# A two-layer block on eight cores: expert weights in full fp32 with gate and up product on the two row halves, table applied before the up product, new order of the convolution part

### What does this kernel compute?

```python
# x: (32, 16, 16, 64), fp32; all products are fp32
x = x + conv_part(ln_c(x), conv_w1, conv_b1, conv_w2, conv_b2)
#   conv_part: covariance of an image's 64 rows, Newton-Schulz square root (5 steps),
#   mean over a row, two centre taps of a 3x3 convolution (ReLU, sigmoid), gate on x
t = x.reshape(32, 256, 64)
z = ln_t(t)
probs = softmax(z @ gate_w + gate_b)               # 16 experts
top_probs, top_idx = top_k(probs, 2); top_probs /= top_probs.sum(-1)
dispatch = sum(one_hot(top_idx, 16) * top_probs)   # (tokens, 16)
hidden = silu(z @ w1[e]) * (z @ w2[e])             # w1, w2: 16 x 64 x 128
out = t + sum_e dispatch[:, e] * (hidden @ w3[e])  # w3: 16 x 128 x 64
```

### What was edited?

The weights w1 and w2 are loaded once, in fp32, one on each half of the partitions, behind the small convolution weights; nothing is split into high and low parts any more, neither weights, gate weights nor tokens. The tokens lie twice, on both halves of the partitions, and each expert's gate product uses one half of TensorE's rows and its up product the other. Steps 0 to 3 use the tokens as they are, and GpSimd multiplies their results by the table; from step 4 on GpSimd multiplies the tokens by the table ahead of the up product, and the down products add up in PSUM. The buffers are three deep for both products. The convolution part has more, smaller stages in a new order, the warming products are fewer and smaller, and the last step is projected straight to tokens x channels, with the residual added by TensorE.

```diff
-LAST_STEPS = 3
 NEWTON = 3
-W_PARTS = 4
-W_EXPERTS = E // W_PARTS
-DISPATCH_PARTS = ((slice(0, 1), slice(1, 3), slice(3, EP)),) * PAIRS
-LAST_BANKS = (6, 0, 1, 2)
-T_BUFS = 4
-G_BUFS = 4
+PLAIN = 4
+TRIPLE = 3
+G_BUFS = 6
+S_BUFS = 4
+XD_BUFS = 4
...
+WARM_AFTER = {("CONV2", 0): 1, ("POOLED", 1): 2, ("CONV1", 1): 1, ("CONV2", 1): 3}
...
-        w1_raw = sb("w1_raw", [P, E, HID])
-        w2_raw = sb("w2_raw", [P, E, HID])
-        w1h = sb("w1h", [P, E, HID], F32R)
-        w1l = sb("w1l", [P, E, HID], F32R)
-        w2h = sb("w2h", [P, E, HID], F32R)
-        w2l = sb("w2l", [P, E, HID], F32R)
+        w_in = sb("w_in", [P, EP, 2, HID])
...
-            for raw, w, arrived in ((w1_raw, ffn_w1, w1_in), (w2_raw, ffn_w2, w2_in)):
-                for h, part in enumerate(halves):
-                    sp.dma_start(raw[part, :, :], w.rearrange("e c h -> c e h")).then_inc(arrived[h], 16)
...
+            for two, part in enumerate(halves):
+                sp.dma_start(w_in[part, :, two, :], w1_v[two]).then_inc(w1_in[two], 16)
+                sp.dma_start(w_in[halves[1 - two], :, two, :], w2_v[two]).then_inc(w2_in[two], 16)
...
-                elif stage == "SPLIT":
-                    raw, high, low = ((w1_raw, w1h, w1l), (w2_raw, w2h, w2l))[c % 2]
-                    part = parts[c // 2]
-                    pool.wait_ge(w_rounded, c + 1)
-                    nc.gpsimd.tensor_tensor(low[:, part, :], raw[:, part, :], high[:, part, :].bitcast(F32), ALU.subtract).then_inc(w_split, 1)
...
+            def scale(n):
                 q, k = divmod(n, EP)
+                arrive(q, k)
+                m = scaled(n) - 1
+                if m >= XD_BUFS:
+                    pool.wait_ge(h2_made, 2 * (n - XD_BUFS + 1))
+                if n == EP:
+                    pool.wait_ge(xst_kept, 1)
+                nc.gpsimd.tensor_tensor(xd[:, m % XD_BUFS, :], xst[:, q, :], disp[:, q, k, :], ALU.mult).then_inc(xd_made, 1)
+            def weigh(n):
+                arrive(0, n)
+                pool.wait_ge(y_kept, n + 1)
+                nc.gpsimd.tensor_tensor(y_buf[:, n, :], y_buf[:, n, :], disp[:, 0, n, :], ALU.mult).then_inc(weighed, 1)
+            def add(n):
                 pool.wait_ge(weighed, n + 1)
-                if k == 1:
-                    nc.gpsimd.tensor_tensor(acc[:, q, :], t_buf[:, (n - 1) % T_BUFS, :], t_buf[:, n % T_BUFS, :], ALU.add).then_inc(accumulated, 1)
-                elif k > 1:
-                    pool.wait_ge(accumulated, q * (EP - 1) + k - 1)
-                    nc.gpsimd.tensor_tensor(acc[:, q, :], acc[:, q, :], t_buf[:, n % T_BUFS, :], ALU.add).then_inc(accumulated, 1)
+                if n > 1:
+                    pool.wait_ge(summed, n - 1)
+                nc.gpsimd.tensor_tensor(y_buf[:, 0, :], y_buf[:, 0, :], y_buf[:, n, :], ALU.add).then_inc(summed, 1)
...
-                elif stage == "HIGH":
-                    for i in range(2):
-                        act.wait_ge(token_normalised, 2 * c + i + 1)
-                        own = slice(i * J // 2, (i + 1) * J // 2)
-                        nc.scalar.activation(xhl[:, c, own, 0, :], tn[:, c, own, :], ACT.Copy).then_inc(high_made, 1)
...
-                elif stage == "ROUND":
-                    raw, high, arrived = ((w1_raw, w1h, w1_in), (w2_raw, w2h, w2_in))[c % 2]
-                    part = parts[c // 2]
-                    for h in range(2):
-                        act.wait_ge(arrived[h], 16)
-                    nc.scalar.activation(high[:, part, :], raw[:, part, :], ACT.Copy).then_inc(w_rounded, 1)
...
+            def keep_plain(n):
+                act.wait_ge(y_made, n + 1)
+                nc.scalar.activation(y_buf[:, n, :], plain_psum(n)[:, :], ACT.Copy).then_inc(y_kept, 1)
...
-            def split_gate():
-                for h in range(2):
-                    dve.wait_ge(gw_in[h], 16)
-                nc.vector.tensor_copy(gw_parts[:, 0, :], gw[:]).then_inc(gw_split, 1)
-                dve.wait_ge(gw_split, 1)
-                nc.vector.tensor_tensor(gw_parts[:, 1, :], gw[:], gw_parts[:, 0, :].bitcast(F32), ALU.subtract).then_inc(gw_split, 1)
...
+                elif stage.startswith("NORMALISE"):
+                    dve.wait_ge(rstd_made[c], k + 1)
+                    for j in range(ROW_PARTS[k].start, ROW_PARTS[k].stop):
+                        last = nc.vector.tensor_scalar(by_token(xn, c)[:, j, :], by_token(xs, c)[:, j, :], moments[:, c, j, 0:1], rstd[:, c, j:j + 1],
+                                                       ALU.subtract, ALU.mult)
+                    last.then_inc(normalised[c], 1)
...
-            def weigh(n):
-                q, k = divmod(n, EP)
-                for own, arrived in zip(DISPATCH_PARTS[q], disp_in[q]):
-                    if k == own.start:
-                        for e in range(2):
-                            dve.wait_ge(arrived[e], 16)
-                dve.wait_ge(y_made, n + 1)
-                if n >= T_BUFS:
-                    before, kb = divmod(n - T_BUFS, EP)
-                    dve.wait_ge(accumulated, before * (EP - 1) + max(1, kb))
-                nc.vector.tensor_tensor(t_buf[:, n % T_BUFS, :], ps_y[n % 2][:, :], disp[:, q, k, :], ALU.mult).then_inc(weighed, 1)
...
-            for n in range(STEPS - LAST_STEPS):
-                for stage, c in late:
-                    if LATE[stage] == n:
-                        stage_of(stage, c)
-                accumulate(n)
...
+            def warm(times):
+                for _ in range(times):
+                    pe.wait_ge(pooled_kept, 1)
+                    nc.tensor.matmul(bank[3][:, 0:P], w_in[:, 0, 0, :], w_in[:, 0, 1, :], start=True, stop=True)
...
             def expand(n):
                 q, k = divmod(n, EP)
-                if q == 0 and 2 * k % W_EXPERTS == 0:
-                    pe.wait_ge(w_split, 2 * (2 * k // W_EXPERTS + 1))
                 for e in range(2):
-                    if n:
-                        pe.wait_ge(silu_done, 2 * n + e - 1)
-                    nc.tensor.matmul(ps_h1[e][:, :], w1h[:, 2 * k + e, :], xst[:, q, :], start=True, stop=False)
-                    nc.tensor.matmul(ps_h1[e][:, :], w1l[:, 2 * k + e, :], xst[:, q, :], start=False, stop=True).then_inc(h1_made, 1)
-                if n in AT_DISPATCH:
-                    transpose_dispatch(AT_DISPATCH.index(n))
+                    done = 2 * n + e
+                    if done >= TRIPLE:
+                        pe.wait_ge(silu_done, done - TRIPLE + 1)
+                    nc.tensor.matmul(ps_h1[done % TRIPLE][:, :], w_in[halves[e], k, e, :], xst[halves[e], q, :], start=True, stop=True).then_inc(h1_made, 1)
+                    if done >= TRIPLE:
+                        pe.wait_ge(hidden_made, done - TRIPLE + 1)
+                    below = halves[1 - e]
+                    if n < PLAIN:
+                        nc.tensor.matmul(ps_h2[done % TRIPLE][:, :], w_in[below, k, e, :], xst[below, q, :], start=True, stop=True).then_inc(h2_made, 1)
+                    else:
+                        pe.wait_ge(xd_made, scaled(n))
+                        nc.tensor.matmul(ps_h2[done % TRIPLE][:, :], w_in[below, k, e, :], xd[below, (scaled(n) - 1) % XD_BUFS, :],
+                                         start=True, stop=True).then_inc(h2_made, 1)
+            def project_plain(n):
+                pe.wait_ge(hidden_made, 2 * n + 2)
+                if n in (1, 3):
+                    pe.wait_ge(y_kept, n)
+                else:
+                    pe.wait_ge(logits_kept, n // 2 + 1)
+                if n == 3:
+                    pe.wait_ge(dT_kept, PAIRS)
                 for e in range(2):
-                    if n:
-                        pe.wait_ge(hidden_made, 2 * n + e - 1)
-                    elif e:
-                        pe.wait_ge(logits_kept, 1)
-                    nc.tensor.matmul(ps_h2[e][:, :], w2h[:, 2 * k + e, :], xst[:, q, :], start=True, stop=False)
-                    nc.tensor.matmul(ps_h2[e][:, :], w2l[:, 2 * k + e, :], xst[:, q, :], start=False, stop=True).then_inc(h2_made, 1)
+                    last = nc.tensor.matmul(plain_psum(n)[halves[1 - e], :], w3[:, 2 * n + e, :], g_buf[:, n % G_BUFS, e, :], start=True, stop=True)
+                last.then_inc(y_made, 1)
             def project(n):
+                q, k = divmod(n, EP)
                 pe.wait_ge(hidden_made, 2 * n + 2)
-                if n >= 2:
-                    pe.wait_ge(weighed, n - 1)
-                elif n == 0:
-                    pe.wait_ge(tanh_made, PAIRS)
-                for e, part in enumerate(halves):
-                    last = nc.tensor.matmul(ps_y[n % 2][part, :], w3[:, 2 * (n % EP) + e, :], g_buf[:, n % G_BUFS, e, :], start=True, stop=True)
-                last.then_inc(y_made, 1)
-            def untranspose(q):
-                pe.wait_ge(accumulated, (q + 1) * (EP - 1))
-                pe.wait_ge(logits_kept, PAIRS)
+                if n == PLAIN:
+                    pe.wait_ge(y_kept, 2)
```

(230 more changed lines are left out.)

461 lines of the change are left out of this document (215 added, 246 removed), and 15 rows, old and new, of the table PLACES.

### Where does the old version spend its time?

One profiled execution on the slowest core, in us unless ns is written; L12 is line 12 of the kernel. 1 busy time (PEld: TensorE's weight loads), 2 busy tenths in 40 slices (PEclk: granted clock), 3 DMA queues, 4 the chain that ended last, 5 costly groups with the idle time before them and its releaser, 6 DMA issues.

```text
span 90.5 us, 1378 instructions; the slowest of 8 cores (88.3 to 90.5 us)
## 1 busy us (share of the span) xinstructions
PE 74.9 (83%) x403; PEld 48.7 (54%) x403; DVE 58.6 (65%) x194; ACT 31.2 (34%) x84; POOL 33.7 (37%) x59
## 2 busy tenths in 40 slices
PE   0049557284699999999999999999999999999980
PEld 0017145162685687738558556466385583763680
DVE  5687344049529459795865999919967656588530
ACT  6032160993130425156414406435044242440000
POOL 5146070799931500350000283550960460640000
PEclk9999999999999999999999999999999999999997
DMA  1699993191000000001399990021799800000101
GB/s 48 122 218 203 218 214 57 21 208 22 0 7 0 4 0 0 0 15 53 73 168 244 218 169 12 18 63 53 122 284 232 168 5 7 0 0 0 58 0 58
DMA packets 10135, 7.60 MB, mean 84 GB/s; under 512 B 3344, under 2 KB 8080, under 8 KB 10128
## 3 DMA queue, kind: packets, MB, share of 16 engines
q1 hardware_dynamic: 10128, 7.52, 40.1%
HBM read 7.19 MB, written 0.33 MB: 83 GB/s over the span
## 4 chain that ended last, share of the span: by engine, by line
PE 71%; DMA 12%; DVE 5%; SPq 4%; ACT 3%; issue 2%; ACTq 0%
PE bank L783 17%; DMA w_raw<-in_L_ffn_w 12%; PE bank L763 11%; PE bank L764 9%; PE bank L772 8%; PE bank L773 8%; PE bank L640 5%; PE bank L743 5%; PE bank L803 4%; SPq L262 3%; ACT w1h L403 2%; DVE gw_parts L449 1%; PE bank L723 1%; DVE gw_parts L447 1%; PE bank L733 1%
## 5 line engine op out<-in xcount | busy, mean ns | idle before, releaser
L587 DVE TENSOR_TENSOR g_buf<-s_buf,bank 128x512 f32<-128x512 f32 x32 | 20.6, 684 | 9.5 <-PE bank L773 5.4
L416 ACT ACTIVATE s_buf<-bank 128x512 f32<-128x512 f32 x32 | 17.7, 594 | 21.4 <-PE bank L764 19.3
L783 PE MATMUL bank<-g_buf,w 128*64 128x512 f32 x64 | 15.7, 606 | 0.2 <-DVE t_buf L600 0.2
L337 POOL TENSOR_TENSOR acc<-acc,t_buf 128x512 f32<-128x512 f32 x9 | 11.6, 1284 | 8.4 <-DVE t_buf L600 7.6
L763 PE MATMUL bank<-xst,w1h 128*128 128x512 f32 x32 | 14.4, 450 | 0.0
L764 PE MATMUL bank<-xst,w1l 128*128 128x512 f32 x32 | 13.4, 418 | 0.0
L772 PE MATMUL bank<-xst,w2h 128*128 128x512 f32 x32 | 13.2, 414 | 0.0
L773 PE MATMUL bank<-xst,w2l 128*128 128x512 f32 x32 | 13.1, 411 | 0.0
L600 DVE TENSOR_TENSOR t_buf<-bank,disp 128x512 f32<-128x512 f32 x16 | 10.7, 688 | 1.8 <-PE bank L783 1.4
L763 PEld LDWEIGHTS bank<-xst,w1h 128*128 128x128 f32 x32 | 6.6, 206 | 6.0 <-issue 4.9
L334 POOL TENSOR_TENSOR acc<-t_buf 128x512 f32<-128x512 f32 x2 | 2.6, 1283 | 14.7 <-DVE t_buf L600 14.7
(11 more groups left out here) (118 smaller groups left out, 100.3 us busy)
## 6 DMA issues: line engine op xcount, KB each, us to landing
disp<-dispatch SPq DMA_DIRECT2D x4, 640.0 KB, 10.2
w_raw<-in_L_ffn_w SPq DMA_DIRECT2D x4, 512.0 KB, 9.4
disp<-dispatch SPq DMA_DIRECT2D x4, 256.0 KB, 6.4
w<-in_L_ffn_w SPq DMA_DIRECT2D x1, 512.0 KB, 4.9
disp<-dispatch SPq DMA_DIRECT2D x4, 128.0 KB, 2.9
xs<-in_x SPq DMA_DIRECT2D x2, 128.0 KB, 2.8
out<-o_buf SPq DMA_DIRECT2D x2, 128.0 KB, 1.7
cw<-in_L_conv_w SPq DMA_DIRECT2D x4, 16.0 KB, 4.8
```

The costliest lines, as they stand in the source:

```text
L337: nc.gpsimd.tensor_tensor(acc[:, q, :], acc[:, q, :], t_buf[:, n % T_BUFS, :], ALU.add).then_inc(accumulated, 1)
L416: nc.scalar.activation(s_buf[:, e, :], ps_h1[e][:, :], ACT.Silu).then_inc(silu_done, 1)
L587: nc.vector.tensor_tensor(g_buf[:, n % G_BUFS, e, :], s_buf[:, e, :], ps_h2[e][:, :], ALU.mult).then_inc(hidden_made, 1)
L783: last = nc.tensor.matmul(ps_y[n % 2][part, :], w3[:, 2 * (n % EP) + e, :], g_buf[:, n % G_BUFS, e, :], start=True, stop=True)
```

### What were the times without the change?

| what | value |
|---|---|
| time of the kernel, median of three (92.29 to 93.11) | 92.52 us |
| span of the profiled execution, slowest core (cores: 88.3 to 90.5) | 90.5 us |
| PE busy | 74.9 us, 83% |
| PE weight load busy | 48.7 us, 54% |
| DVE busy | 58.6 us, 65% |
| ACT busy | 31.2 us, 34% |
| POOL busy | 33.7 us, 37% |
| mean granted TensorE clock, core 2 | 0.994 |
| chain that ended last | PE 71%, DMA 12%, DVE 5%, SPq 4%, ACT 3% |
| in that chain: DMA of w1 and w2 | 12% |
| start of the first expert product on PE, and of the first product with the table on DVE | 33.80 us, 44.45 us |
| mean of a GpSimd operation on 128x512 fp32 (sums of the steps) | 1284 ns |

### Did it help?

Change in run time: +3.4%.

| | before | after |
|---|---|---|
| time, median of four | 92.81 us | 96.63 us |
| range | 92.29 to 93.55 | 95.09 to 97.53 |
| median of the two executions used below | | 95.56 us (95.09 and 96.02) |
| span of the profiled execution, slowest core | 90.5 us | 94.2 us (run of 96.02 us) |
| spans of the eight cores | 88.3 to 90.5 us | 87.4 to 94.2 us |

The changed kernel is slower by 3.4%: the ratio of the times is 1.0337, with a 95% interval of 1.0226 to 1.0447. That is a loss of about 3.1 us.

What follows compares the result with a forecast made beforehand. TensorE was taken to bound the expert part, and a chain of small stages held up by loads and split work the front. 92.5 - 7.3 - 1.0 - 1.5 + 1.0 = 83.7 us, range 79.5 to 89.0.

Steps and rivals of the forecast that it cites:

- allowed 1.0 us: Before step 4: waiting for the routing table, and the three-deep ring, were taken to add 1.0 us.
- the first table's way with four steps of TensorE: Before step 4: 10.65 us to the table's first product plus 1.28 us scaling, together about as long as four steps.
- the forecast 8.3: Front part, before the first expert product: gains of 7.3 us from waits and 1.0 us from a shorter way.
- 25.5: Start of the first expert product: near 25.5 us, from 33.8 us before.
- 7.3 us for the waits: Front part: ScalarE's 3.55 and 3.00 us for weights and VectorE's 2 us gate split go; 7.3 us gained.
- 1.0 us for a shorter way to the first product: Front part: without fp32r token copies and separate centring, the way to the first product is about 1 us shorter.
- a step to stay at 2.9 us: Expert steps: overlapping fp32 pairs cost 1.94 us against 1.93 for eight fp32r products, so steps stay about 2.9 us.
- The feared way to 115 us: Expert steps: without row-half overlap each of sixteen costs another 1.94 us, near 115 us; slower by over 1%: chance 0.09.
- The tail: After the last down product: most of 2.61 us of last products and the last weighing overlap or vanish, some 1.5 us.

### Why was the prediction wrong?

The forecast was 83.7 us, a gain of 8.8 us on 92.5. Measured were 95.56 us, a loss of 3.4% or about 3.1 us (96.63 us by the median of all runs). Its direction was wrong, and one term of its sum did most of that.

**The main cause: the routing table moved in front of the up product, and TensorE stands for it.** The forecast saw that the table must now be there before step 4 and allowed 1.0 us. With the table left out of all up products (tokens used unscaled, both tables still loaded) the kernel took 87.92 us, 4.9% under the kernel before (ratio 0.9512, 0.9470 to 0.9553), so the placement costs 95.56 - 87.92 = 7.6 us. That term was 6.6 us too small. In the kernel before, the table was applied after the down product, and TensorE stood 0.2 us for it in all; now its load, and GpSimd's scaling behind it, come before the next product. The 7.6 us are measured against no table at all in these steps; the new step with the table applied behind the down product was not run.

**The forecast looked at one table only.** It compared the first table's way with four steps of TensorE. The second is the dearer one: with the table left out for the second pair alone the kernel took 89.66 us, 5.9 us less, and with the first pair's table left out too another 1.7 us less. On the slowest core steps 8 and 9 took 13.9 us instead of 5.5. The second table's write and load queue behind the first's: the write took 4.89 us on that core and 1.8 us once the first table's late part was not loaded. But that change alone gave only 3.2 us (92.32 us); the load of the table itself stayed long, 10.8 us from issue to landing for its largest part on the slowest core of that run, against 10.3 us on the same core before that change. That part is first needed at step 11, and on five of the eight cores of the changed kernel TensorE stood for it. The scaling work on GpSimd was at most a small part: with the second pair scaled by the first pair's table, which is already there, the kernel took 90.46 us, 0.8 us above the 89.66 without any scaling of that pair.

**The wait made the chip's cores unequal, and on some it cost the clock.** The cores spanned 87.4 to 94.2 us, against 88.3 to 90.5 before, and 83.9 to 85.9 without the table in the up products. The time is that of the slowest core. On core 3 TensorE idled half of 3.2 us and was then granted 0.54 of its clock over 11.2 us, near the 1.2 GHz level; four down products took 3.61 us instead of 1.87. By an estimate from these figures, 11.2 x (1 - 0.54) = 5.2 of the 13.9 - 5.5 = 8.4 us that this core lost there are the clock. Core 6, at full clock throughout, lost 5.8 us to waits in steps 8 to 11 and spanned 92.6 us, so on the whole kernel the clock adds only some 1.6 us to what the wait costs. In twelve executions of the two kernels without the table in the up products no core's mean clock was under 0.998.

**The front part gave 3.9 us of the forecast 8.3.** The direction held: with the splits and the wait for the weights gone, the first expert product started at 29.87 us, not at 33.80, but the forecast said 25.5. It took 7.3 us for the waits and 1.0 us for a shorter way to the first product. Pair 1's first convolution stage did come 6.25 us earlier. But the way from there to the first expert product became longer, not shorter: 5.46 us instead of 3.14, of which the gate logits are 0.9 us, turning and copying the tokens 0.8 and the warming products 0.6. So 1.0 us forecast as saved was 2.3 us lost.

The warming products were in the kernel before too, nine larger ones with 4.57 us in its chain of waits, and the forecast had no term for them. The changed kernel's seven stand in TensorE's order ahead of the pooled vector of pair 1 and the token transposes. Without them the kernel took 91.95 us, 3.6 us less, and the first expert product started at 27.17 us; with the table out of the up products too, taking them away turned 87.92 into 85.53 us, 2.4 us less. They bought no clock that shows: the second gate product took 0.85 us with and without them.

**The steps were costed about rightly.** The forecast took the row halves to overlap and a step to stay at 2.9 us. A pair of steps took 5.5 us, 5.80 before, and the way from the first expert product to the last pair of down products took 47.5 us both before and in the kernel without the table in its up products. The feared way to 115 us, row halves one after the other, did not occur. So full fp32 products on row halves cost nothing in the expert part; the 0.3 us that each regular pair of steps gained don't show in its whole, and where they went was not looked into.

**The tail was costed about rightly.** It gave 9.2 - 7.5 = 1.7 us; the forecast said 1.5.

On the slowest core the spans add up: 3.9 us earlier start, 1.7 us shorter tail, 9.3 us longer steps, 94.2 - 90.5 = 3.7 us. The forecast's error adds up too: it was 95.56 - 83.7 = 11.9 us, of which the table makes 6.6. Without the table in the up products and without the warming products the kernel took 85.53 us, 2.8 us above the 82.7 that the forecast gives without its 1.0 us for the table; the first expert product started at 28.22 us there on the slowest core, 2.7 us later than forecast.

### What carries over to other kernels?

When a value that arrives by a long way (logits, search, write, load) is moved from behind a product to in front of it, its latency moves from off the critical engine onto it; cost the arrival of every instance and every part of it, the second as well as the first, on the slowest core and behind what its queue still holds. An engine relieved by such a move pays only if it was the limit: VectorE had 12.7 us less work here, and the kernel was slower. Dummy products meant to keep an engine's clock up stand in its order like real ones, so time the real products behind them with and without them. A part that starts earlier isn't yet a gain: follow the way from it to the work that it is for.

### What did the runs show of the hardware that was not expected?

The first 3.7 us of dense expert products ran at half speed (0.85 us between gate products, 0.43 later), while the granted clock of that stretch, 29.80 to 33.50 us, reads 1.00; the durations are as at the lower level. This came with and without warming products ahead, after a stretch in which TensorE was busy 8.51 of 9.80 us with small products (20.00 to 29.80 us). The kernel before has it too: its first products took 0.43 us each, and 0.23 from 38.5 us on, 4.7 us after the first. The cores of one launch, which do the same work on the same amounts, had the write of the second table land between 1.8 and 4.9 us after its issue.
